# Splitting the last transfers, moving the last table steps and the path word in a graph attention kernel

## The diff under test

The transfers of the last group (106 partitions) are split in two, of 96 and of 10 partitions: its load, its h store and its q store. The last edges' `place` on TensorE goes ahead of the projections of that step, and ScalarE's table copy t_low ahead of its q copy `keep`. The last match_replace of the squeeze is left out, and over_i is written inside round 13 of the rounds 0 to 15. The gathers of buckets with no nodes left (only number 511) have 64 rows instead of 128.

```diff
+    FILLED = -(-N // BUCKET)
+    EVEN = LAST // 16 * 16
...
+        def stored(b):
+            return 16 * (len(range(b, ND + 1, GB)) + (b == ND % GB))
...
                 need(sp, sn_h, EG * (g - GB + 1))
-                sp.dma_start(n_x[0:parts, b], node_rows(x, g, parts)).then_inc(sn_x[b], 16)
+                even = parts // 16 * 16
+                if even < parts:
+                    sp.dma_start(n_x[even:parts, b], node_rows(x, g, parts)[even:parts]).then_inc(sn_x[b], 16)
+                sp.dma_start(n_x[0:even, b], node_rows(x, g, parts)[0:even]).then_inc(sn_x[b], 16)
...
+                    if parts < 128:
+                        sp.dma_start(node_rows(h_dram, g - 2, parts)[EVEN:parts], n_h[EVEN:parts, b]
+                                     ).then_inc(sn_hout[b], 16)
+                        parts = EVEN
                     sp.dma_start(node_rows(h_dram, g - 2, parts), n_h[0:parts, b]).then_inc(sn_hout[b], 16)
...
+                    if parts < 128:
+                        sp.dma_start(node_rows(q_dram, g - 3, parts)[EVEN:parts], n_q[EVEN:parts, b]
+                                     ).then_inc(sn_qout[b], 16)
+                        parts = EVEN
                     sp.dma_start(node_rows(q_dram, g - 3, parts), n_q[0:parts, b]).then_inc(sn_qout[b], 16)
...
-                    dve.wait_ge(sn_x[b], 16 * (g // GB) + 16)
+                    dve.wait_ge(sn_x[b], 16 * (g // GB) + (32 if parts % 16 else 16))
...
                 if dense(g2):
                     turn(1)
+                if g + 1 == SPANS[-1]:
+                    table_scalar(act, len(SPANS) - 2)
+                if dense(g2):
                     keep()
...
-                if g in SPANS[1:-1] or g + 1 == SPANS[-1]:
-                    table_scalar(act, span_of(g) - (g in SPANS))
+                if g in SPANS[1:-1]:
+                    table_scalar(act, span_of(g) - 1)
...
-                if 0 <= g - 1 < NG:
+                if 0 <= g - 1 < NG - 1:
                     place(g - 1)
...
                 if dense(g - 2):
                     turn(g - 2, 1)
+                if g == NG - 1:
+                    place(g)
+                if dense(g - 2):
                     project(g - 2, 0)
...
-                dve.match_replace(t_left[:], t_slots[:, 0, 8 * r:8 * r + 8], source, 0.0).then_inc(st_left, 1)
-                dve.wait_ge(st_left, r + 1)
+                if r + 1 < ROUNDS:
+                    dve.match_replace(t_left[:], t_slots[:, 0, 8 * r:8 * r + 8], source, 0.0).then_inc(st_left, 1)
+                    dve.wait_ge(st_left, r + 1)
...
-            dve.wait_ge(st_badsum, 1)
-            dve.tensor_scalar(over_i[:], p_rank[0:1, 0:1], 0.0, None, ALU.is_gt).then_inc(s_over, 1)
+                if r == ROUNDS - 3:
+                    dve.wait_ge(st_badsum, 1)
+                    dve.tensor_scalar(over_i[:], p_rank[0:1, 0:1], 0.0, None, ALU.is_gt).then_inc(s_over, 1)
...
-                    pool.indirect_dma_start(a_h[:, b, j, :], None, h_dram,
-                                            bass.IndirectOffsetOnAxis(ap=a_idx[:, b, j:j + 1], axis=0)
+                    rows = 64 if isinstance(k, int) and 2 * k + j >= FILLED else SLOTS
+                    pool.indirect_dma_start(a_h[0:rows, b, j, :], None, h_dram,
+                                            bass.IndirectOffsetOnAxis(ap=a_idx[0:rows, b, j:j + 1], axis=0)
```

More of the change, by code:

```diff
@@ L87, in gnn_kernel @@
     assert NB == FIELDS * 128 and 1 << BITS > CAP and FIELDS * BITS <= 24 and FIELDS * CAP == 64 and SPANS[-1] == NG
+    assert 0 < EVEN < LAST < 128
     assert 128 * N <= 1 << 23 and FULL < ET - 1 and REST > 0
@@ L864, in attend_pool @@
             for b in range(GB):
-                pool.wait_ge(sn_hout[b], 16 * len(range(b, ND + 1, GB)))
+                pool.wait_ge(sn_hout[b], stored(b))
             def step(m, b):
@@ L905, in squeeze_early @@
                     dve.match_replace(t_row[:, 1], t_slots[:, 1, 8 * r:8 * r + 8], t_row[:, 1], 0.0).then_inc(st_left, 1)
-                    dve.wait_ge(st_left, ROUNDS + r + 1)
+                    dve.wait_ge(st_left, ROUNDS + r)
             def step(m, b):
@@ L1084, in _ @@
             for b in range(GB):
-                sp.wait_ge(sn_hout[b], 16 * len(range(b, ND + 1, GB)))
-                sp.wait_ge(sn_qout[b], 16 * len(range(b, ND + 1, GB)))
+                sp.wait_ge(sn_hout[b], stored(b))
+                sp.wait_ge(sn_qout[b], stored(b))
             either(sp, general_sync, attend_sync)
```

## What the kernel has to compute

```python
h = jnp.maximum(_layernorm(x), 0.0)
q = (h[src] @ qW).reshape(-1, 4, 32)
k = (h[dst] @ kW).reshape(-1, 4, 32)
v = (h[dst] @ vW).reshape(-1, 4, 32)
e = jnp.exp(jnp.clip(jnp.einsum('ehd,ehd->eh', q, k), -10.0, 10.0))
att = e / (segment_sum(e, src, N)[src] + 1e-8)
out = x + segment_sum((att[:, :, None] * v).reshape(-1, 128), src, N)
```

## Where the time went without the edit

| | before |
|---|---|
| median of 3 runs | 980.27 us (979.16 to 980.88) |
| profiled execution | 980.33 us, span 978.6 us |
| TensorE / VectorE / ScalarE / GpSimd busy | 89% / 91% / 82% / 70% |
| granted TensorE clock, mean | 0.981 |
| indirect DMA a_h, L871 | x512, 960 ns each on GpSimd |

### Its profile

The page is one execution under the profiler, slowest core; times in us unless marked ns, Lnnn a source line. Parts: engine busy times, 40 slices in busy tenths (PEclk is TensorE's granted clock), DMA queues, the critical chain, the costliest instruction groups (busy, mean ns, idle before and its releaser), DMA issues.

```text
span 978.6 us, 26867 instructions
## 1 busy us (share of the span) xinstructions
PE 867.1 (89%) x6056; PEld 734.5 (75%) x6056; DVE 893.9 (91%) x3125; ACT 801.4 (82%) x2447; POOL 687.7 (70%) x967
## 2 busy tenths in 40 slices
PE   3899999999982899989999899999998999999996
PEld 1677677777762788878888787888887888888885
DVE  8999999999978789999999899999998888888887
ACT  1899999989983688878888788888887888888884
POOL 4767677776730777777777777777777777777773
PEclk9999999999996799999999999999999999999999
DMA  3588878888761566666666666666666666666663
GB/s 114 190 302 276 294 279 286 292 273 306 272 242 59 143 169 182 167 164 178 173 173 165 173 171 167 173 164 174 167 172 159 178 179 174 173 173 172 173 174 96
DMA packets 199431, 188.66 MB, mean 193 GB/s; under 512 B 21529, under 2 KB 172433, under 8 KB 199375
## 3 DMA queue, kind: packets, MB, share of 16 engines
q1 hardware_dynamic: 182991, 154.43, 50.5%
q0 software_dynamic: 16384, 33.59, 14.8%
HBM read 111.04 MB, written 76.89 MB: 192 GB/s over the span
## 4 chain that ended last, share of the span: by engine, by line
issue 31%; DVE 27%; POOL 22%; PE 10%; DMA 6%; ACT 3%; POOLq 0%; ACTq 0%; DVEq 0%
POOL a_h L871 21%; DVE n_stats L634 6%; DMA a_h<-h_rows,a_idx 5%; DVE e_count L594 4%; PE p_q L751 3%; DVE e_hot L588 2%; DVE n_q L620 2%; PE p_rank L707 2%; DVE e_put L613 2%; DVE e_one L608 1%; PE p_rank L1053 1%; DMA n_x<-in_x 1%; ACT a_off L993 1%; DVE t_left L804 1%; PE p_tab L1044 1%
## 5 line engine op out<-in xcount | busy, mean ns | idle before, releaser
L871 POOL DMA_INDIRECT a_h<-h_rows,a_idx x512 | 491.5, 960 | 183.9 <-issue 146.6
L987 ACT ACTIVATE a_T<-p_tab 128x512 f32<-128x512 f32 x256 | 152.6, 596 | 62.7 <-PE p_tab L1047 55.2
L1026 PEld LDWEIGHTS p_q<-a_res,a_hot 128*98 128x98 f32 x1024 | 139.2, 165 | 37.0 <-DVE a_mean L941 10.3
L1026 PE MATMUL p_q<-a_res,a_hot 128*98 128x132 f32 x1024 | 158.9, 278 | 8.8 <-DVE a_res L947 6.5
L993 ACT ACTIVATE a_off<-iota_f,place_col 128x98 f32<-128x98 f32 x512 | 161.9, 368 | 0.0
L671 ACT ACTIVATE n_h<-n_x,n_bias,n_rstd 128x128 f32<-128x128 f32 (+1 forms) x392 | 160.3, 481 | 0.3 <-POOL n_bias L574 0.3
L1036 PE MATMUL p_hT<-a_q,a_T 98*128 98x128 f32 x1024 | 157.2, 276 | 0.7 <-ACT a_T L987 0.7
L1044 PE MATMUL p_tab<-ident,a_h 128*128 128x128 f32 x512 | 104.4, 285 | 47.5 <-DMA a_h<-h_rows,a_idx 43.2
L1036 PEld LDWEIGHTS p_hT<-a_q,a_T 98*128 98x128 f32 x1024 | 136.3, 192 | 1.4 <-ACT a_T L987 1.1
L1053 PE MATMUL p_rank<-kv_w,a_T 128*128 128x256 f32 x512 | 133.2, 383 | 0.0
L1053 PE MATMUL p_tab<-kv_w,a_T 128*128 128x256 f32 x512 | 131.8, 380 | 0.0
(11 more groups left out here) (121 smaller groups left out, 1529.5 us busy)
## 6 DMA issues: line engine op xcount, KB each, us to landing
a_q<-q_rows SPq DMA_DIRECT2D x256, 98.0 KB
a_x<-in_x SPq DMA_DIRECT2D x255, 98.0 KB
out<-a_out SPq DMA_DIRECT2D x255, 98.0 KB
n_x<-in_x SPq DMA_DIRECT2D x48, 512.0 KB, 4.1
h_rows<-n_h SPq DMA_DIRECT2D x48, 512.0 KB, 5.0
q_rows<-n_q SPq DMA_DIRECT2D x48, 512.0 KB, 5.0
a_h<-h_rows,a_idx POOLq DMA_INDIRECT x512
n_x<-in_x SPq DMA_DIRECT2D x1, 424.0 KB
```

The source lines that it names most:

```text
L871: pool.indirect_dma_start(a_h[:, b, j, :], None, h_dram, bass.IndirectOffsetOnAxis(ap=a_idx[:, b, j:j + 1], axis=0)).then_inc(sa_h[b], 16)
L987: act.activation(a_T[:, bh % 2].rearrange("p a b -> p (a b)"), p_aT[bh % 2][:], ACT.Relu).then_inc(sa_Tc, 1)
L1026: last = pe.matmul(p_sum[0:BUCKET, j * W:(j + 1) * W], a_hot[:, bp, j, :], a_res[:, c, j, :], start=True, stop=True)
```

## Forecast, written ahead of the run

VectorE's squeeze, then GpSimd's back-to-back gathers, were taken to set the time. Earlier squeeze start 4.4, its end 1.2 and last gather 0.6 make 6.2 us off 980.27, so 974.1; given as 974.3 us, range 972.6 to 977.0 us.

## Timing with the edit

The edit saved 0.59% of the run time.

The kernel after takes 973.26 us (median of 6 runs, 972.68 to 975.17) beside 979.84 us (median of 6 runs, 978.54 to 980.88) for the kernel before: 6.58 us between the medians, and a ratio of 0.9941 with a 95% interval of 0.9929 to 0.9952, that is 4.7 to 7.0 us less, with 5.8 us as the ratio's own estimate. The profiled execution took 972.83 us, with a span of 971.1 us instead of 978.6 us.

The account below looks back on a forecast made before the run.

Parts of the forecast that it names:

- Squeeze first, then a row of gathers without slack: VectorE's squeeze precedes the first gather, then GpSimd issues one every 1.24 us; time saved ahead should reach the end whole.
- The load of the last nodes: Ahead of the squeeze: VectorE idled 1.66 us for the 50 GB/s node load; split, it lands in time, 1.65 us earlier.
- The new order: Ahead of the squeeze: last edges placed before the projections, t_low can run near 285.65 us; 2.75 us of the earlier start.
- The end of the squeeze: Between last MAX8 and pay_i: match_replace and over_i go, only the 1.3 us branch read stays; about 1.2 us less.
- The last gather: End of the kernel: half the rows take about 0.4 us off its 0.94 us, perhaps as much off landing; 0.6 us.
- The last q store would have held the a_q loads: After an earlier squeeze end, the 49 GB/s store would hold these loads; split, it lands in some 4 us, keeping the gain.

## Looking back

### Why the prediction was right, and which of its steps missed

The main cause: VectorE's squeeze of the first table part starts 4.82 us sooner, and from its last MAX8 to the first instruction behind the branch, the copy pay_i, 1.17 us pass instead of 2.65 us. So the first gather starts at 310.27 us instead of 316.53 us, and since GpSimd issues the gathers one behind the other, these 6.26 us reach the end. The medians differ by 6.58 us (973.26 beside 979.84 us; 4.7 to 7.0 us by the ratio) where 6.2 us were summed up and 974.3 us were given. With order, load and end of the squeeze put back together, and the other parts of the change left in, the kernel took 979.20 us beside 979.75 us for the kernel before: the gain is in those three.

- **Squeeze first, then a row of gathers without slack.** Right. From the first gather to the last, 646.32 us passed before and 646.05 us after the change, though all of it was shifted by 6.3 us, and GpSimd's pauses within it stayed at about 0.3 us each. That the two agree so closely is partly luck: over all profiled kernels this stretch ran from 644.07 to 647.72 us.
- **The load of the last nodes, 1.65 us.** Right. Split into 96 and 10 partitions, it was to land before VectorE needs it. In the kernel before VectorE waited 1.66 us for it ahead of bn_stats; with the load put back into one piece alone, the wait was 1.57 us and the table copy t_all came 1.85 us later, some 0.2 us of it the later start of that trace. In the kernel before, 106 partitions moved at about 50 GB/s where transfers of 128 partitions moved at up to 403 to 416 GB/s, an eighth. The Trainium skill, "DMA: Bandwidth & Descriptors", section "Why a DMA increments its semaphore by 16 and not by 1", says that a transfer gets the largest number of engines up to 16 that divides the outermost dimension of both sides, which is 2 for 106, 16 for 96 and 10 for 10 partitions. By that rule, the rates of this trace agree: 2 of 16 is the eighth.
- **The new order, 2.75 us.** Right. The last edges were to be placed ahead of the projections, and the table copy t_low made ahead of the q copy. With the old order alone, t_all came 3.12 us later (288.97 instead of 285.85 us), 0.19 us of it the later start of that trace. The load and the order were put at 4.4 us together and measured 4.82 us. The term that was mis-sized is the 0.22 us put between the end of ScalarE's copy ahead of t_low (285.43 us) and t_low: after the change t_low starts at 285.23 us, 0.11 us before that copy ends. The other 0.1 us is the earlier start of the trace. What the sum did not see is that a part of the 4.8 us is TensorE's clock, told in the last section.
- **The end of the squeeze, 1.2 us.** Mechanism right, size small. From the last MAX8 to pay_i it was 2.65 us before and 1.17 us after; with this part put back alone it was 2.64 us, and 1.42 us of the first gather's delay are its own. The forecast counted a match_replace (0.63), over_i (0.16) and a branch read of 1.3 us, which make 2.09 of the 2.65 us; TensorE's transposition, 0.52 us from its start to pay_i, was left out. The read of 1.3 us, taken from TensorE's gap behind over_i, was to stay in the path, and it did not: after the change TensorE starts 0.05 us after the last MAX8, so it has its branch behind it. What stays is 0.65 us from the end of the transposition to pay_i, most likely VectorE's own read, which runs while TensorE transposes.
- **The last gather, 0.4 us on GpSimd and about as much in landing, 0.6 us together.** The step on GpSimd failed: half the rows took 0.91 us instead of 0.94 us, so the issue of a gather hardly goes by its rows. The landing, counted from the start of the issue, was 3.12 to 3.25 us with 64 rows and 3.89 to 4.10 us with 128 for the last gather; but other gathers of 128 rows landed within 3.13 us too, so it is not shown that the rows did it. That the end of the kernel still came near the 0.6 us of the sum (15.75 us from the last gather's start to the end before, 14.78 us after) is luck, as two of its terms were off, and the times do not resolve it (with 128 rows 975.15 us beside 979.75 us before, a ratio of 0.9949 where the whole change has 0.9941, and the intervals overlap).
- **The last q store would have held the a_q loads, which bring the q rows for the second stage, and taken gain back.** The first half was right: in one piece the store ran to about 315 us and the loads were issued at 315.98 us instead of 308.22 us. The second half failed: the kernel with the stores in one piece took 973.91 us (beside 978.87 us before), the last gather was at 956.26 us where the change has 956.32 us. TensorE's first product with a_q came only 0.79 us later, because it waits for the first gathered rows anyway, and the gathers run ahead of it. The split store took about 2.2 us, where 4 us had been put.

What stays open: how much of the gain each of the smaller parts brings in time. Estimated from the ratios to the kernel before, putting back the order costs 2.4 us, the load 2.2, the end of the squeeze 1.0, the last gather 0.8 and the stores 0.4 us, each with about 1.7 us either way, and order, load and end together 5.1 us. The stretch from first to last gather varied between the profiled executions of these kernels from 644.07 to 647.72 us with its work the same but for the rows of the last gather, which is more than each part is worth. What varies there is GpSimd's own time for the 512 gathers, 489.21 us in the shortest stretch and 492.86 us in one of the two longest; the pauses add up to the same. Why it varies is open. The events ahead of the first gather are steady to 0.3 us, and the shares above are theirs.

### What to carry to other kernels

When one engine's stage ends with a serial part, and what follows is a stream that runs without slack, each microsecond ahead of the stream's first item is one off the total: look for what that serial part waits for, and move work that nothing waits for behind it. Give a remainder transfer a partition count that divides well, but expect gain only where a wait ends on it: the same split moved the table copy by 1.85 us on the load, which VectorE waited for, and nothing that could be shown on the stores. Prepare the word that decides a branch some rounds ahead of the branch, so that the other engines have made their reads by then: here that and one match_replace less took 1.42 us out of the path.

### What the runs showed of the hardware that was not expected

TensorE's clock fell at the very place of the change, in the kernel before and in the one with those three parts put back, and not in the one after. The windows view, 283 to 291 us, TensorE alone, of the kernel with order, load and end of the squeeze put back (stretch, us, busy and count, granted clock, DMA share, GB/s):

```profile
283.00:285.00 2.00, 0.63 (x4) 1.00 0.64 260
285.00:287.00 2.00, 1.78 (x8) 0.57 0.61 246
287.00:289.00 2.00, 2.00 (x12) 0.58 0.28 113
289.00:291.00 2.00, 0.94 (x13) 1.00 0.18 74
```

A granted clock of 0.57 of the full 2.4 GHz over 2 us is mostly the lower level, 1.2 GHz. It came right behind a stretch in which TensorE had been busy for 0.63 of 2 us, and a projection took 2.04 us there. In the kernel before it was 1.79 us at 0.63 of the clock; after the change it is 1.11 us at the full 2.4 GHz. The kernels with only the order or only the load put back stayed at full clock too, and the one with the load had the same 0.63 of 2 us and then 0.60 of the next 2 us. So what brings the clock down is not shown.

This slower projection stood in the path of t_low. First the kernel before, then the one with only the old order, which kept the full clock:

```profile
285.19 1.79 PE L751 MATMUL p_q<-q_w,n_hT 128*128 128x128 f32 x8 [1.05 <-DVE n_q L620]
...
287.08 0.60 ACT L660 ACTIVATE n_q<-p_q 128x512 f32<-128x512 f32 x1 [1.65 <-PE p_q L751]
```

```profile
284.07 1.06 PE L768 MATMUL p_q<-q_w,n_hT 128*128 128x128 f32 x8
...
285.42 0.58 ACT L677 ACTIVATE n_q<-p_q 128x512 f32<-128x512 f32 x1
```

ScalarE's q copy n_q starts 0.10 us after the slow projection has ended, and t_low follows 2.94 to 2.97 us behind n_q in each kernel with the old order (288.36 behind 285.42 us, 290.05 behind 287.08 us). As an estimate from these rows, the projection at 1.06 us would have let t_low start about 0.7 us sooner in the kernel before, and about 1.0 us sooner in the one with three parts put back. So some 0.7 of the 4.82 us at t_all is the clock. The delays do not tell this by their sum: order and load put back singly delay t_all by 3.12 and 1.85 us, 4.97 us together, and all three by 5.07 us (290.92 instead of 285.85 us). But the late load moves this projection by only 1.15 us (285.22 instead of 284.07 us), and the low clock makes up the rest. The clock was not tested by itself.

A gather of half the rows took 0.91 us on GpSimd instead of 0.94 to 0.95 us: its issue is nearly a fixed cost at these sizes. Whether the landing follows the rows is not shown.
